# Attention over 4096 pixels: value products in groups of eight key tiles instead of four, and the row sums shared out anew

### What is the reference?

```python
def conv1x1(x, w):
    gain = 1.0 / np.sqrt(w.shape[1])
    return jnp.einsum('bchw,oc->bohw', x, w * gain)

def casual_attention(q, k, v):
    score = jnp.einsum('bcn,bcm->bnm', q, k)
    score = jax.nn.softmax(score, axis=-1)
    return jnp.einsum('bnm,bcm->bnc', score, v)

# feature_map: 8 x 512 x 64 x 64, L = 64 latent channels, 256 concepts
th = conv1x1(feature_map, w_theta).reshape(B, L, HW)
ph = conv1x1(feature_map, w_phi).reshape(B, L, HW)
g = conv1x1(feature_map, w_g).reshape(B, L, HW)
lat = casual_attention(th, ph, g).reshape(B, L, H, W)
sa_out = gamma_sa * conv1x1(lat, w_o) + feature_map
enc = conv1x1(sa_out, w_theta).reshape(B, L, HW)
phi_c = jnp.broadcast_to(concepts.T[None], (B, L, concepts.shape[0]))
lat2 = casual_attention(enc, phi_c, phi_c).reshape(B, L, H, W)
out = gamma_moca * conv1x1(lat2, w_o) + sa_out
```

### Which lines change?

Value products are issued in four groups of eight tiles a block in place of eight groups of four. `probs` has 16 slots in place of 8. GpSimd adds the tiles with t mod 4 other than 3 (24 of 32), VectorE the other 8, two steps behind the step in which it comes to them, and joins the two sums at the end of the block. To make room, `queries_shift` holds two blocks in place of the whole image: ScalarE's copy of its 64 rows in the projection goes, and a DMA copies them from `queries` once a block. The diff, cut to its core:

```diff
@@ -15,8 +15,13 @@
 KEYTILES = PIXELS // PART
 CTILES = CONCEPTS // PART
 XSLOTS = 2
-NE = 8
-AV = 4
+NE = 16
+AV = 8
+
+POOL_TILES = [t for t in range(KEYTILES) if t % 4 != 3]
+DVE_TILES = [t for t in range(KEYTILES) if t % 4 == 3]
+DVE_SUMS = len(DVE_TILES) + 1
+ADD_LAG = 2
 XPOOL = 2
 PAIRS = BLOCKS // 2
 LEAD = 3
...
@@ -273,6 +279,11 @@
                 sp.dma_start(raw(search_q[:, parity, :]), raw(queries_flat[:, q_cols(b, j)]))\
                   .then_inc(search_q_loaded[parity], 16)
 
+            def load_shift_q(b, j):
+
+                sp.dma_start(raw(queries_shift[0:64, j % 2, :]), raw(queries_flat[0:64, q_cols(b, j)]))\
+                  .then_inc(shift_loaded[j % 2], 16)
+
             sp.dma_start(ident[:, :], consts).then_inc(consts_in, 16)
 
             def counted(value):
...
@@ -350,6 +363,9 @@
                 load_search_q(b, j + 2, j % 2)
 
             def attend(b, j, side):
+                if j < BLOCKS - 1:
+                    sp.wait_ge(scores_ready, counted((b * BLOCKS + j) * KEYTILES))
+                    load_shift_q(b, j + 1)
                 if j == 0:
                     load_side(b, j, side)
                 if side >= 2:
...
@@ -431,21 +447,24 @@
                     pool.wait_ge(g_ready, b * BLOCKS + j + 1)
                     split_x(b * BLOCKS + j + 1, 1 - parity)
 
-            def add_even(b, j, t):
+            def add_share(b, j, t):
 
                 kb = b * BLOCKS + j
-                if t % 2 or t == 0:
+                if t not in POOL_TILES[1:]:
                     return
                 pool.wait_ge(probs_ready, kb * KEYTILES + t + 1)
-                if t == 2:
+                if t == POOL_TILES[1]:
                     if not (isinstance(kb, int) and kb == 0):
-                        pool.wait_ge(probs_added, kb * KEYTILES)
-                    nc.gpsimd.tensor_tensor(even_total[:, :], probs[:, 0, :], probs[:, 2, :], ALU.add)\
-                        .then_inc(even_added, 2)
+                        pool.wait_ge(probs_added, kb * DVE_SUMS)
+                    nc.gpsimd.tensor_tensor(pool_total[:, :], probs[:, 0, :], probs[:, 1, :], ALU.add)\
+                        .then_inc(pool_added, 2)
                     return
-                pool.wait_ge(even_added, kb * (KEYTILES // 2) + t // 2)
-                nc.gpsimd.tensor_tensor(even_total[:, :], even_total[:, :], probs[:, t % NE, :], ALU.add)\
-                    .then_inc(even_added, 1)
+                pool.wait_ge(pool_added, kb * len(POOL_TILES) + POOL_TILES.index(t))
+                nc.gpsimd.tensor_tensor(pool_total[:, :], pool_total[:, :], probs[:, t % NE, :], ALU.add)\
+                    .then_inc(pool_added, 1)
+
+            def added_up_to(t):
+                return len([u for u in POOL_TILES if u <= t])
 
             def lat_step(n1, lane=lanes[0]):
                 pool.wait_ge(lat_high, n1 + 1)
...
@@ -521,9 +540,7 @@
                 act.wait_ge(thetaphi_ready, kb + 1)
                 nc.scalar.activation(keys_high[0:64, block_cols(j)], tp[64:128, :], ACT.Copy)
                 nc.scalar.activation(keys_high[64:128, block_cols(j)], tp[64:128, :], ACT.Copy)
-                nc.scalar.activation(queries_flat[0:64, q_cols(b, j)], tp[0:64, :], ACT.Copy)
-                nc.scalar.activation(queries_shift[0:64, block_cols(j)], tp[0:64, :], ACT.Copy)\
-                    .then_inc(high_ready, 1)
+                nc.scalar.activation(queries_flat[0:64, q_cols(b, j)], tp[0:64, :], ACT.Copy).then_inc(high_ready, 1)
                 act.wait_ge(g_ready, kb + 1)
                 if not (isinstance(kb, int) and kb == 0):
                     act.wait_ge(g_turned, kb)
...
@@ -539,10 +556,10 @@
                 act.wait_ge(sums_turned, kb + FIRST)
                 nc.scalar.activation(sums_t[:, :], sum_bank[:, :], ACT.Copy).then_inc(sums_copied, 1)
 
-            def copy_shift(b, j):
+            def copy_shift(b, j, parity):
 
                 act.wait_ge(shift_ready, b * BLOCKS + j + 1)
-                nc.scalar.activation(queries_shift[64:65, block_cols(j)], max_bank[0][0:1, :], ACT.Copy)\
+                nc.scalar.activation(queries_shift[64:65, parity, :], max_bank[0][0:1, :], ACT.Copy)\
                     .then_inc(shift_taken, 1)
 
             def exp_scores(b, j, t):
...
@@ -550,10 +567,11 @@
                 started = not (isinstance(n, int) and n < NE)
                 act.wait_ge(scores_ready, n + 1)
                 if started:
-                    if t % 2:
-                        act.wait_ge(probs_added, (n - NE + 1))
+                    kb, u = (b * BLOCKS + j, t - NE) if t >= NE else (b * BLOCKS + j - 1, t - NE + KEYTILES)
+                    if u in DVE_TILES:
+                        act.wait_ge(probs_added, kb * DVE_SUMS + DVE_TILES.index(u) + 1)
                     else:
-                        act.wait_ge(even_added, (b * BLOCKS + j) * (KEYTILES // 2) + (t - NE) // 2 + 1)
+                        act.wait_ge(pool_added, kb * len(POOL_TILES) + POOL_TILES.index(u) + 1)
                     act.wait_ge(probs_used, n - NE + 1)
                 nc.scalar.activation(probs[:, t % NE, :], score_bank[t % 2][:, :], ACT.Exp).then_inc(probs_ready, 1)
 
...
@@ -719,28 +737,29 @@
                     dve.wait_ge(g_ready, kb + 1)
                     split_x(kb + 1, 1 - parity)
 
-            def add_odd(b, j, t):
+            def add_share(b, j, t):
 
                 kb = b * BLOCKS + j
-                n = kb * KEYTILES + t
-                if t % 2 == 0 or t == 1:
+                if t not in DVE_TILES[1:]:
                     return
-                dve.wait_ge(probs_ready, n + 1)
-                if t == 3:
+                dve.wait_ge(probs_ready, kb * KEYTILES + t + 1)
+                if t == DVE_TILES[1]:
                     if not (isinstance(kb, int) and kb == 0):
-                        dve.wait_ge(probs_added, kb * KEYTILES)
-                    nc.vector.tensor_tensor(total_bank[:, :], probs[:, 1, :], probs[:, 3, :], ALU.add)\
-                        .then_inc(probs_added, 4)
+                        dve.wait_ge(probs_added, kb * DVE_SUMS)
+                    nc.vector.tensor_tensor(total_bank[:, :], probs[:, DVE_TILES[0] % NE, :],
+                                            probs[:, DVE_TILES[1] % NE, :], ALU.add).then_inc(probs_added, 2)
                     return
-                dve.wait_ge(probs_added, n - 1)
+                dve.wait_ge(probs_added, kb * DVE_SUMS + DVE_TILES.index(t))
                 nc.vector.tensor_tensor(total_bank[:, :], total_bank[:, :], probs[:, t % NE, :], ALU.add)\
-                    .then_inc(probs_added, 1 if t == KEYTILES - 1 else 2)
-                if t == KEYTILES - 1:
-                    dve.wait_ge(probs_added, n)
-                    dve.wait_ge(even_added, (kb + 1) * (KEYTILES // 2))
-                    dve.wait_ge(sums_turned, kb + FIRST)
-                    nc.vector.tensor_tensor(total[:, :], total_bank[:, :], even_total[:, :], ALU.add)\
-                        .then_inc(probs_added, 1)
+                    .then_inc(probs_added, 1)
+
+            def merge_sums(b, j):
+                kb = b * BLOCKS + j
+                dve.wait_ge(probs_added, (kb + 1) * DVE_SUMS - 1)
+                dve.wait_ge(pool_added, (kb + 1) * len(POOL_TILES))
+                dve.wait_ge(sums_turned, kb + FIRST)
+                nc.vector.tensor_tensor(total[:, :], total_bank[:, :], pool_total[:, :], ALU.add)\
+                    .then_inc(probs_added, 1)
 
             def normalize(b, j):
                 kb = b * BLOCKS + j
...
@@ -796,12 +814,16 @@
                         if done < SEARCHES == SEARCHED[t]:
                             finish_max(n + 1)
                         done = SEARCHED[t]
+                    add_share(b, j, t - ADD_LAG)
                     if t == DVE_TURN and not first:
                         normalize(b, j - 1)
                     if side >= 1 and t in DVE_CONCEPT:
                         concept_step(DVE_CONCEPT[t], n - BLOCKS, n - BLOCKS)
                     if side >= 2 and t in DVE_OUTPUT:
                         output_step(DVE_OUTPUT[t], n - 2 * BLOCKS, n - 2 * BLOCKS)
+                for t in range(KEYTILES - ADD_LAG, KEYTILES):
+                    add_share(b, j, t)
+                merge_sums(b, j)
 
             def tail(pair, concept):
                 blocks = list(tail_blocks(pair, concept))
...
@@ -1017,12 +1040,13 @@
                     ahead = t + LEAD
                     if ahead < KEYTILES or not last:
                         if ahead == KEYTILES:
+                            pe.wait_ge(shift_loaded[1 - parity], 16 * (b * (BLOCKS // 2) + (j + 1) // 2 + 1))
                             pe.wait_ge(shift_taken, kb + 2)
                         pe.wait_ge(probs_ready, n + LEAD - 1)
                         if ahead < KEYTILES:
-                            score(b, j, ahead)
+                            score(b, j, ahead, parity)
                         else:
```

(29 more changed lines are left out.)

### What does the profiler show before the change?

The page is one execution under the profiler, slowest core; times in us unless marked ns, Lnnn a source line. Parts: engine busy times, 40 slices in busy tenths (PEclk is TensorE's granted clock), DMA queues, the critical chain, the costliest instruction groups (busy, mean ns, idle before and its releaser), DMA issues.

```text
span 3809.8 us, 59255 instructions
## 1 busy us (share of the span) xinstructions
PE 3542.4 (93%) x15304; PEld 2039.4 (54%) x15304; DVE 2516.8 (66%) x4079; ACT 1861.2 (49%) x3137; POOL 1651.3 (43%) x1220
## 2 busy tenths in 40 slices
PE   6999999999999989999899989999999999999974
PEld 5444455556555565555655546555555556555542
DVE  6666476674777657775677747777477775777643
ACT  4444454445544554545545445444455445444531
POOL 2444434443444434444344443444344444444432
PEclk9999999999999999999999999999999999999986
DMA  4000120002222241221422223222232223122278
GB/s 130 5 9 8 33 76 18 17 14 87 75 68 71 66 128 50 71 72 59 129 73 72 71 65 105 73 72 69 80 106 65 69 59 123 53 67 69 66 219 269
DMA packets 210525, 288.37 MB, mean 76 GB/s; under 512 B 78512, under 2 KB 79024, under 8 KB 210352
## 3 DMA queue, kind: packets, MB, share of 16 engines
q1 hardware_dynamic: 210352, 286.31, 25.0%
HBM read 185.60 MB, written 83.89 MB: 71 GB/s over the span
## 4 chain that ended last, share of the span: by engine, by line
PE 80%; DVE 7%; issue 7%; DMA 2%; ACT 2%; POOL 0%; DVEq 0%; SPq 0%; ACTq 0%; POOLq 0%
PE sum_bank L1037 25%; PE max_bank L852 12%; PE score_bank L917 11%; PE score_bank L919 10%; DVE tile_max L694 4%; PE score_bank L882 4%; PE side_bank L970 3%; PE side_bank L882 2%; PE side_bank L930 1%; DVE total_bank L736 1%; PE side_bank L985 1%; PE side_bank L987 1%; PE side_bank L932 1%; PE side_bank L870 1%; PE side_bank L963 1%
## 5 line engine op out<-in xcount | busy, mean ns | idle before, releaser
L558 ACT ACTIVATE probs<-score_bank 128x512 f32<-128x512 f32 x2048 | 1206.3, 597 | 1235.6 <-PE score_bank L919 1212.3
L694 DVE TENSOR_REDUCE tile_max<-max_bank 128x1 f32<-128x512 f32 (+1 forms) x1920 | 1288.2, 687 | 664.8 <-PE max_bank L852 632.5
L447 POOL TENSOR_TENSOR even_total<-even_total,probs 128x512 f32<-128x512 f32 x896 | 1173.1, 1309 | 1200.9 <-ACT probs L558 1184.7
L1037 PE MATMUL sum_bank<-probs,values 128*64 128x512 f32 x4096 | 991.8, 605 | 0.0
L917 PE MATMUL score_bank<-queries,keys_high 128*128 (+1 forms) x2048 | 851.5, 416 | 24.8 <-ACT probs L558 18.2
L852 PE MATMUL max_bank<-keys_high,search_q 128*128 128x512 f32 x1792 | 801.3, 448 | 56.3 <-DVE tile_max L694 44.8
L919 PE MATMUL score_bank<-queries_shift,keys_low 128*128 (+1 forms) x2048 | 811.8, 396 | 0.0
L736 DVE TENSOR_TENSOR total_bank<-total_bank,probs 128x512 f32<-128x512 f32 x896 | 618.9, 691 | 118.9 <-ACT probs L558 114.6
L852 PEld LDWEIGHTS max_bank<-keys_high,search_q 128*128 128x128 f32 x1792 | 337.9, 189 | 463.0 <-DVE tile_max L694 301.7
L1037 PEld LDWEIGHTS sum_bank<-probs,values 128*64 128x64 f32 x4096 | 248.6, 136 | 478.1 <-issue 408.8
L917 PEld LDWEIGHTS score_bank<-queries,keys_high 128*128 128x128 f32 x2048 | 390.0, 190 | 169.2 <-ACT probs L558 89.4
(11 more groups left out here) (159 smaller groups left out, 3266.4 us busy)
## 6 DMA issues: line engine op xcount, KB each, us to landing
x_in<-in_x SPq DMA_DIRECT2D x64, 1024.0 KB, 5.5
resid<-in_x SPq DMA_DIRECT2D x56, 1024.0 KB, 5.6
out<-resid SPq DMA_DIRECT2D x56, 1024.0 KB, 4.1
search_q<-queries SPq DMA_DIRECT2D x64, 256.0 KB, 3.1
lat_in<-lat_scratch SPq DMA_DIRECT2D x120, 128.0 KB, 3.1
mix_in<-lat_scratch SPq DMA_DIRECT2D x112, 128.0 KB, 3.2
mix_in<-clat_scratch SPq DMA_DIRECT2D x112, 128.0 KB, 3.3
lat_scratch<-lat_out SPq DMA_DIRECT2D x64, 128.0 KB, 2.0
```

The source lines that it names most:

```text
L447: nc.gpsimd.tensor_tensor(even_total[:, :], even_total[:, :], probs[:, t % NE, :], ALU.add)\
L558: nc.scalar.activation(probs[:, t % NE, :], score_bank[t % 2][:, :], ACT.Exp).then_inc(probs_ready, 1)
L694: nc.vector.reduce_max(out, searched[:, :], AX.X).then_inc(max_taken, 1)
L1037: mm(sum_bank[half, :], values[:, u, :], probs[:, u % NE, :], start=u < 2, stop=u >= KEYTILES - 2).then_inc(probs_used, 1)
```

### How long did it take before?

| what | before |
|---|---|
| median of 3 runs | 3809.92 us (3807.68 to 3812.79) |
| profiled execution | 3811.99 us, span 3809.8 us |
| TensorE matmul busy | 3542.4 us (93%), 15304 instructions |
| VectorE busy | 2516.8 us (66%) |
| ScalarE busy | 1861.2 us (49%) |
| GpSimd busy | 1651.3 us (43%) |
| chain that ended last | PE 80%, DVE 7%, issue 7%, DMA 2%, ACT 2% |

### What happened to the run time?

Run time went down by 2.3%.

| kernel | median | ratio to the kernel before, 95% interval |
|---|---|---|
| before | 3811.24 us | |
| after | 3722.72 us (3722.2 to 3725.91) | 0.9771 (0.9754 to 0.9788) |

The change makes the kernel 2.3% faster, 88.5 us. The forecast was 3760 us in a range of 3722 to 3815: the way was right, the time lies 0.7 us inside the lower edge, and the gain is about 1.8 times the 50 us that were forecast.

The account below looks back on a forecast made before the run. TensorE was taken to bound the kernel, 3542 of 3810 us busy. The sum was 3810 - 40 (bursts) - 8 (VectorE's additions) - 5 (ScalarE's copy) = 3757 us, given as 3760 us, range 3722 to 3815.

Parts of the forecast that it names:

- fewer bursts: On TensorE, four bursts of value products a block, not eight: 0.21 us each for three of four gone, 40 us gained.
- VectorE's relief: VectorE gives away 8 of 16 additions a block; net gain 8 us of TensorE's 44.8 us of waits for searches.
- the price of bunching: Between bursts, eight steps of TensorE without a burst take about 6.0 us, VectorE's eight reductions and two additions about 6.4.
- the type: On TensorE, a burst is fp32 between fp32r products; entering and leaving it cost about 0.21 us.
- the burst beside a turn: At step 3, one burst that goes stands next to a turn, which is fp32 as well: its saving is nothing.
- The searches bunched between long bursts: Bunched searches and VectorE's work make TensorE wait 0.4 us more in 256 groups: 100 us, about 3860 us; chance slower 0.13.
- ScalarE's copy and its 5 us: In the projection, the copy of the shifted queries goes; of TensorE's 10.0 us wait there, 5 us were counted as gained.
- GpSimd's larger share counted as free: GpSimd takes 8 more additions a block, 670 us against 1201 us idle; sixteen tiles of buffer cover its lag: nothing counted.
- The additions' lag: On VectorE, the row-sum additions no longer wait for the newest tile; no size of its own was given.

### Why was the prediction right, and where it was off?

The changed kernel ran in 3722.72 us, 0.9771 of the time before (0.9754 to 0.9788); the forecast was 3760 us, faster with a chance of 0.8, in a range from 3722 to 3815. The time is inside by 0.7 us, which is luck. The way and the two mechanisms were right, fewer bursts (the value products of one group, back to back) and VectorE's relief; the size of the second was not.

The main cause of the outcome: TensorE's search products wait for VectorE's reductions, which empty the two banks they write, and the change takes VectorE's row-sum additions out of the way of those reductions; without that, groups of eight gain next to nothing. With the old row sums put back, and everything else of the change kept, the kernel took 3802.47 us (0.9963 of before), so about 73 us of the gain by the ratios, 80 by the medians, hang on the new sums; TensorE's wait for the reductions was then 95.2 us, against 1.6 us with the new sums. From the kernel before to the changed one the span fell by 89.0 us: TensorE's busy time by 46.3, its idle time by 42.7, and the searches' wait alone by 43.2 (44.8 to 1.6).

- **VectorE's relief, forecast as 8 us of a wait of 44.8.** This is the term that was mis-sized: the wait fell by 43.2 us. The step that failed is the price of bunching, some 37 us of waits that longer stretches of searches between the bursts were to bring. It was put as TensorE's 6.0 us for eight steps against VectorE's 6.4 for eight reductions and two additions, and both sides were off: at 1.23 searches a step there are ten reductions, and the stretch in the trace after lasts 8.45 us, since side products stand in it. What the sum left out is the burst behind the stretch: there VectorE does the last two reductions while TensorE is 3.58 us in value products. (That is read from one stretch; the 1.6 us are all listed waits of the whole run.) With the old sums it does bring waits, 95.2 us with groups of eight against 44.6 with groups of four. The new sums are so worth about 46 us with groups of four (3805.49 us with the old, 3760.45 with the new) and about 73 with groups of eight. The additions' effect lay in their place as well as in their number: with VectorE still adding 16 of 32 tiles, but two steps late and behind the reductions, the kernel took 3753.04 us.
- **Fewer bursts, forecast as 0.21 us each for three of four, 40 us.** The sum came out near by luck, as two errors offset. The local price was too low: what the rows around one burst show (0.20 us by 0.09 ahead and 0.11 behind) leaves out what is fixed inside. Bursts of four, eight and sixteen records last 1.01, 1.87 and 3.58 us, so that 0.16 us are fixed inside, and the whole is 0.37 us. And the price doesn't reach the end in full: between groups of four and of eight, with the new sums, lie 31 us by the ratios and 38 by the medians, 0.12 to 0.15 us a burst; groups of two took 3840.86 us, 0.16 us for each of 512 more bursts. With the old sums the same change of groups brought nothing that can be told from zero (3805.49 and 3802.47 us): TensorE's busy time fell by 65.6 us and its idle time rose by 55.7. So the two terms can't be added as the prediction did; the gain of fewer bursts comes through only where VectorE keeps up.
- **What sets the fixed price.** The prediction laid it to the type, fp32 between fp32r. The trace of the kernel before speaks against the type alone. An fp32 product of the concept attention (128 rows x 65 columns, two records) there:

```profile
2013.66 0.39 PE L852 MATMUL max_bank<-keys_high,search_q 128*128 128x512 f32 x1
2013.89 1.02 PE L970 MATMUL side_bank<-cprobs,cvalues 128*65 128x512 f32 x2
2014.65 0.50 PE L852 MATMUL max_bank<-keys_high,search_q 128*128 128x512 f32 x1
2014.98 0.39 PE L917 MATMUL score_bank<-queries,keys_high 128*128 x1
```

It starts 0.23 us behind its fp32r neighbour, as like products do, and the two products to 2014.98 take 1.09 us, of which 0.23 are the search and 0.86 its own: twice the 0.43 us between the starts of its two records, with nothing fixed left over. The fp32r products with 64 columns are also 0.23 us apart. The value products differ from both in that they alternate between the two halves of the output partitions, and they take 0.43 us each where the other fp32 product takes 0.86, as if a pair ran side by side. The Trainium skill, TensorEngine Tiling (Array Packing), Key Properties, says that changing the tiling mode drains TensorE. The trace agrees with a drain at the edges of a burst, 0.37 us; that the mode is its cause was not isolated here. What the burst beside a turn (the fp32 products that turn the sums of the block before) saved, forecast as nothing, was not isolated either.
- **The searches bunched between long bursts, the rival that would have ended at 3860 us.** The mechanism is real: it is what ate the gain of the groups of eight with the old sums, by 50.6 us more of waits where the rival had 100. It didn't make the kernel slower even there (0.9963), and the new sums remove it.
- **ScalarE's copy and its 5 us.** TensorE's wait there fell from 10.0 to 4.5 us, about what was counted. With only the ring of two blocks and the sixteen slots the kernel took 3805.49 us, 0.9974 (0.996 to 0.9989): about 10 us, 4 to 15 by the interval. The ring and the slots were not taken apart.
- **GpSimd's larger share counted as free.** It was, as far as the waits show: its time rose by 634 us to 61% of the span, at 1284 ns an addition against 693 on VectorE, and it still idled 738 us ahead of them. The Trainium skill, GPSIMD Engine Reference, Engine selection, sends elementwise additions to VectorE because GpSimd is about 2x slower; the trace agrees with the factor (1.85). But VectorE had reductions in hand that TensorE waited for, and GpSimd had none.
- **The additions' lag.** The prediction credited it with the split, as additions that no longer wait for the newest tile. They still do: VectorE idles 102.8 us ahead of them for ScalarE's tiles, 114.6 before. Given the new split the lag is worth nothing: without it 3725.46 us, against 3722.72.

The sum in the order of the parts, by the ratios: the ring and the slots 10 us, the new sums at groups of four 46, the groups of eight on top of them 31, together 87. In another order the shares differ: with the groups of eight first they bring about 4 us, and the new sums then 73.

### What carries over to other kernels?

When an engine that fills few buffers is paced by another that empties them, look at what the second engine does between two emptyings, in its own program order, not at its busy share: here VectorE at 66% busy was enough to hide nearly the whole gain of a TensorE saving. Two changes can be worth more together than apart; here the longer groups gained about 4 us alone and 31 us once VectorE had room (by the ratios). A price read between neighbouring rows is what the engine pays there; what reaches the end has to be measured, and was less than half here.

### What did the runs show that was not expected?

- A burst of column-split products costs a fixed 0.37 us however long it is (0.09 to 0.10 ahead, 0.16 inside, 0.11 behind; at 4, 8 and 16 records alike). The rows around bursts of one length show only the first and the last part; it takes two lengths to see the middle one. Of the sum, 0.12 to 0.16 us reach the kernel's time.
- TensorE's busy share says little of the distance to the best time: it was 95% in the slowest kernel (3840.86 us, groups of two) and 94% in the fastest, with the same matmuls. The Trainium skill, Trainium Kernel Development and Optimization, Performance Expectations, calls matmul busy time a bad metric because matmuls are pipelined; these two agree.
- VectorE's additions with the lag and the old split made it busier (2552.0 us against 2499.0) and the kernel faster by 46 us by the ratios (3753.04 against 3802.47).
